# A last phase folded into the expert loop: whole rows are gathered, mixed and scattered into the result

## The chip, the cores and the metric

The kernel runs on one core of a Trainium2 chip. The metric is the time of one execution in microseconds of device time, the median of the timed runs. A core has five engines with an instruction queue each: TensorE (PE), VectorE (DVE), ScalarE (ACT), GpSimd (POOL) and SyncE (SP). DMA transfers are issued here from SyncE's queue (plain ones) and from GpSimd's queue (gathers and scatters by row index).

## The reference, cut to what matters

x has 4 x 1024 rows of 128 numbers. Three steps follow each other, the first and the last with the same weights:

```python
x = x + 0.5 * ffn(layernorm(x))
x = x + attention(layernorm(x))
x = x + 0.5 * ffn(layernorm(x))

def ffn(y):                       # y: layernorm(x), 4096 rows
    eid = argmax(y @ centroids.T)             # one of 8 experts per row
    alpha = sigmoid(sum(y * centroids[eid]))
    yn = (y - mean(y)) * rsqrt(var(y) + EPS)
    h = relu((yn * ln_g[eid] + ln_b[eid]) @ w1[eid] + b1[eid])     # 512 wide
    return y + alpha * (h @ w2[eid] + b2[eid])
```

So a row of the result is x + 0.5 y + 0.5 alpha (h w2 + b2), in which y = x * rstd + shift is the first normalisation of that row.

## The kernel before, in words

Rows lie as 32 tiles of 128 rows. The program is a sequence of phases, each a block that ends with a barrier of all engines: setup, route 0, expert loop 0, the projections q, k, v, attention, route 1, expert loop 1, and the last phase.

A **route phase** (`route_phase`, f = 0 or 1) normalises each row twice (ScalarE writes y, then xn), computes the affinities on TensorE, and finds for each row its place in a list sorted by expert, padded so that a tile of 128 places has one expert: 39 tiles (`SLOTS`), of which 39 x 128 - 4096 = 896 places stay empty. It stores xn to DRAM in 4 chunks (L419) and leaves two index tables, `gather_row` and `scatter_row`. The empty places have scatter indices past row 4095. In route 1 attention's projection is added to x first (L264). At the end VectorE turns the exponential (L408, on ScalarE) into alpha / 2 (L342, L343), while the barrier waits for SyncE to see all rows stored.

An **expert phase** (`expert_phase`) goes over the 39 tiles. For each one GpSimd gathers 128 rows of xn, TensorE transposes them (L614), ScalarE applies ln_g and ln_b (L555), TensorE multiplies by w1 (L618), VectorE adds b1 (L580), TensorE transposes the four blocks (L628), ScalarE applies the ReLU (L565), TensorE multiplies by w2 (L648), VectorE adds b2 into `yo` (L594), GpSimd scatters `yo` into `ys_dram` (L544), where the empty places have rows of their own. GpSimd's order is written out by hand: six gathers first, then, for tile i, the gather of tile i + 6 and the scatter of tile i. The gather waits until the transpose has freed its buffer (four buffers), the scatter waits for `out_ready` of its tile:

```python
for i in range(SLOTS):
    if i + NX + AHEAD - 1 < SLOTS:
        gather(i + NX + AHEAD - 1)
    pool.wait_ge(out_ready, i + 1)
    nc.gpsimd.indirect_dma_start(sh.ys_dram, ...)
```

VectorE's queue takes, per tile, the hidden-layer addition two tiles ahead and then the output addition. ScalarE's takes the ReLU and then the scaling three tiles ahead. TensorE frees an output bank by waiting for `out_ready` of two tiles before. Ahead of and behind its loop VectorE adds 0.5 y to x, four tiles at a time, four times each (`add_half_y`, L599).

After expert loop 1 comes the **last phase** (`last_phase`): SyncE loads the scattered rows back in 4 chunks (L677), VectorE computes x + (alpha / 2) row for 32 tiles (`mix_group`, L668), SyncE stores 8 groups to the result (L693). After expert loop 0 the projections' phase does the same load-back and mix, and that stays.

Of the kernel before, what the change touches and what calls it, by code (L numbers as in the profile page):

```python
# [15 lines left out]
F, E = 512, 8  # L16
# [22 lines left out]
HT = TB // 2  # L39

# [9 lines left out]
def serial(eng, sem):  # L50

    count = [0]

    def link(ins):
        count[0] += 1
        ins.then_inc(sem, 1)
        eng.wait_ge(sem, count[0])
    return link
# [41 lines left out]
def setup_phase(nc, sh, a):  # L100

    with ExitStack() as ctx:
        sem = lambda n: ctx.enter_context(nc.semaphore(n))
        cgb_in = sem("su_cgb")
        pool_step, consts, dve_step = sem("su_pool_step"), sem("su_consts"), sem("su_dve_step")
# [14 lines left out]
        def _(pool):  # L120
            link = serial(pool, pool_step)
# [8 lines left out]
        def _(dve):  # L130
            nc.vector.memset(sh.onesb[:], 1.0).then_inc(dve_fill, 1)
            nc.vector.memset(sh.neg_half[:], -0.5).then_inc(dve_fill, 1)
            nc.vector.memset(sh.ones8[:], 1.0).then_inc(dve_fill, 1)
# [3 lines left out]
            link = serial(dve, dve_step)  # L137
            link(nc.vector.memset(sh.keep[:], 1.0))
            nc.vector.memset(sh.keep[:, :, 0:1], 0.0).then_inc(dve_fill, 1)
            dve.wait_ge(dve_fill, 6)  # L140
# [69 lines left out]
def route_phase(nc, sh, f, a):  # L210
# [5 lines left out]
    with ExitStack() as ctx:  # L216
        sem = lambda n: ctx.enter_context(nc.semaphore(f"r{f}_{n}"))
        sb = lambda n, s, d: ctx.enter_context(nc.sbuf_tensor(f"r{f}_{n}", s, d))
        dve_step, pool_step = sem("dve_step"), sem("pool_step")
# [5 lines left out]
        if f == 0:  # L225
            act_step, fills, consts = sem("act_step"), sem("fills"), sem("consts")
# [3 lines left out]
        hi_times_tile = sem("hi_times_tile")  # L230
        yT = [sb(f"yT{i}", [P, 4 * P], F32) for i in range(2)]
# [23 lines left out]
        def _(dve):  # L255
            link = serial(dve, dve_step)
# [33 lines left out]

            dve.wait_ge(rank_ready, 1)
# [10 lines left out]
            link(nc.vector.tensor_tensor_scan(upto[:], sh.ones8[:], ntiles[:], 0.0, ALU.mult, ALU.add))  # L302
# [38 lines left out]
            dve.wait_ge(exp_ready, 1)  # L341
            link(nc.vector.tensor_scalar(ex[:], sh.half_alpha[:], 2.0, 2.0, ALU.mult, ALU.add))  # L342
            link(nc.vector.reciprocal(sh.half_alpha[:], ex[:]))  # L343

        @blk.gpsimd
        def _(pool):
            link = serial(pool, pool_step)
# [12 lines left out]
        def _(act):  # L360
# [37 lines left out]
            aff_transposed(NG4 - 1)  # L398
            for c in range(NCHUNK - 1):
                rows(1, c, sh.y, sh.xn, xn_ready)  # L400
# [5 lines left out]
            rows(1, NCHUNK - 1, sh.y, sh.xn, xn_ready)  # L406
            act.wait_ge(mx_ready, 1)
            nc.scalar.activation(sh.half_alpha[:], sh.mx[:], ACT.Exp, scale=-1.0).then_inc(exp_ready, 1)  # L408
            if f == 0:
                fill_last(nc, act, serial(act, act_step), sh, fills)  # L410

        @blk.sync
        def _(sp):
            if f == 0:
                load_weights(sp, sh, a)
            dst = sh.xn_dram.rearrange("(t p) d -> p t d", p=P)
# [3 lines left out]
            sp.wait_ge(xn_stored, 16 * NCHUNK)  # L420

# [72 lines left out]
def expert_phase(nc, sh, f):  # L494

    with ExitStack() as ctx:
# [4 lines left out]
        gathered = [sem(f"gathered{k}") for k in range(NX)]  # L501
# [5 lines left out]
        xg = [sb(f"xg{k}", [P, D], F32) for k in range(NX)]  # L507
# [8 lines left out]
        turn = lambda m, k: m * (GT // NX) + k // NX  # L516
        assert AHEAD <= count(True)
# [12 lines left out]
        def _(pool):  # L530

            def gather(i):
                if i >= NX:
                    pool.wait_ge(xT_ps, i - NX + 1)
                nc.gpsimd.indirect_dma_start(xg[i % NX][:], None, sh.xn_dram,  # L535
                                             bass.IndirectOffsetOnAxis(ap=sh.gather_row[:, i:i + 1], axis=0)) \
                  .then_inc(gathered[i % NX], 16)
            for i in range(NX + AHEAD - 1):
                gather(i)
            for i in range(SLOTS):  # L540
                if i + NX + AHEAD - 1 < SLOTS:
                    gather(i + NX + AHEAD - 1)
                pool.wait_ge(out_ready, i + 1)
                nc.gpsimd.indirect_dma_start(sh.ys_dram,  # L544
                                             bass.IndirectOffsetOnAxis(ap=sh.scatter_row[:, i:i + 1], axis=0),
# [767 lines left out]
```

## Time and profile before

| | us |
|---|---|
| timed runs, median of 3 (lowest, highest) | 949.8 (945.92, 949.95) |
| profiled execution, span of the core | 951.7 |
| expert loop 1 with its barriers, in that execution | 115.3 |
| last phase, in that execution | 16.0 |
| busy in the span: TensorE, VectorE, ScalarE, GpSimd | 763.0, 646.2, 494.1, 325.5 |

The profiled execution is one execution, recorded by the hardware profiler; the profile gives its span from the first to the last instruction, and its own time is 951.7 us by that, 1.9 us above the median of the timed runs. A share of busy time is an average over stages with different limits, so the rows below are taken from single stages. "Idle before" is the time an engine stood still ahead of an instruction, with what ended it; "issue" stands for time in which it waited for nothing that the profile shows.

### The profile page before, as it was taken

Reading aid. Unit: us, or ns where it says so; the run is one execution under the profiler, and the core shown is the slowest. Engines: PE = TensorE matmul, PEld = TensorE weight load, DVE = VectorE, ACT = ScalarE, POOL = GpSimd, SP = SyncE. Lnnn points to the kernel's source line nnn. Section 1 sums busy time; section 2 is a strip of 40 time slices with the busy share of each in tenths; the row PEclk is TensorE's granted clock in tenths of the full one; section 3 lists DMA queues with packets and bytes.
Section 4 is the critical chain, followed back from the end, with each engine's and each line's share of the span. In section 5 each row is a group of like instructions: output and inputs, shape, how many; then the busy total and the mean of one; then the engine's idle time right before and its main releaser. Section 6 shows DMA issues by size and latency. Waiting matters only on the chain. (4 is left out here: it accounts for less than half of the span.)

```text
span 951.7 us, 20513 instructions
## 1 busy us (share of the span) xinstructions
PE 763.0 (80%) x5640; PEld 373.7 (39%) x5641; DVE 646.2 (68%) x1614; ACT 494.1 (52%) x747; POOL 325.5 (34%) x392
## 2 busy tenths in 40 slices
PE   2469996383999999799997999988999974499980
PEld 1247774251233323233332333333333352277760
DVE  7744343683977887588876887886888879643433
ACT  7744442481065565456754665565656648244430
POOL 6347774564111211121121112211221124477760
PEclk9769999596598998789988999998999997599995
DMA  9511111345011001101110111011001101211116
GB/s 286 174 50 51 51 51 37 89 137 178 21 38 37 17 25 36 28 19 32 38 37 5 37 38 27 18 33 38 22 21 34 38 2 45 64 51 51 52 42 179
DMA packets 52512, 53.02 MB, mean 56 GB/s; under 512 B 8685, under 2 KB 40593, under 8 KB 52288
## 3 DMA queue, kind: packets, MB, share of 16 engines
q1 hardware_dynamic: 47424, 41.54, 15.1%
q0 software_dynamic: 4992, 10.23, 4.0%
q8 instruction: 57, 0.93, 0.4%
q14 instruction: 39, 0.32, 0.1%
HBM read 33.63 MB, written 18.11 MB: 54 GB/s over the span
## 5 line engine op out<-in xcount | busy, mean ns | idle before, releaser
L1090 DVE TENSOR_REDUCE block_max<-psum 128x4 f32<-128x512 f32 x612 | 396.3, 686 | 92.5 <-PE psum L1158 61.3
L1039 ACT ACTIVATE a_probs<-psum 128x1024 f32<-128x1024 f32 (+1 forms) x320 | 287.4, 940 | 215.4 <-PE psum L1178 214.5
L1152 PE MATMUL psum<-k_op,q_op 64*128 64x128 bf16 (+2 forms) x1360 | 214.0, 277 | 43.7 <-PEq L705 16.2
L1018 POOL TENSOR_SCALAR_AFFINE_SELECT a_probs<-a_probs 128x512 f32<-128x512 f32 x128 | 80.1, 636 | 419.3 <-ACT a_probs L1039 419.3
L1152 PEld LDWEIGHTS psum<-k_op,q_op 64*128 64x128 bf16 x1360 | 86.2, 98 | 247.2 <-DVE block_max L1090 181.5
L1202 PE MATMUL psum<-a_probs,v_aug 128*32 128x512 f32 (+3 forms) x1536 | 166.7, 522 | 0.8
L1178 PE MATMUL psum<-q_op,k_op 64*128 64x512 bf16 (+3 forms) x768 | 139.3, 339 | 8.8 <-issue 8.8
L580 DVE TENSOR_TENSOR e_hid<-psum,b_bc 128x512 f32<-128x512 f32 x78 | 54.0, 692 | 89.3 <-PE psum L618 89.3
L544 POOL DMA_INDIRECT ys_dram<-e_yo,scatter_row x78 | 77.3, 991 | 36.5 <-issue 18.3
L535 POOL DMA_INDIRECT e_xg<-xn_dram,gather_row x78 | 76.5, 981 | 38.4 <-issue 18.3
L648 PE MATMUL psum<-w_sb,e_hT 128*128 x624 | 86.2, 281 | 3.0 <-ACT e_hT L565 3.0
L618 PE MATMUL psum<-w_sb,e_xT 128*128 x156 | 84.6, 625 | 1.6 <-issue 1.5
L648 PEld LDWEIGHTS psum<-w_sb,e_hT 128*128 128x128 f32 x624 | 75.6, 191 | 23.9 <-issue 22.8
L565 ACT ACTIVATE e_hT<-psum 128x512 f32<-128x512 f32 x78 | 46.6, 597 | 70.0 <-PE psum L628 70.0
L555 ACT ACTIVATE e_xT<-psum,cgbT 128x128 f32<-128x128 f32 x78 | 35.7, 458 | 62.2 <-PE psum L614 62.2
L1178 PEld LDWEIGHTS psum<-q_op,k_op 64*128 64x128 bf16 x768 | 44.6, 95 | 37.3 <-issue 33.3
L1158 PE MATMUL psum<-mask_qk,identb 128*128 128x512 bf16 x136 | 58.5, 430 | 0.0
L1202 PEld LDWEIGHTS psum<-a_probs,v_aug 128*32 128x32 f32 x1536 | 34.4, 110 | 42.5 <-issue 39.7
L594 DVE TENSOR_TENSOR e_yo<-psum,b_bc 128x128 f32<-128x128 f32 x78 | 22.8, 292 | 40.9 <-PE psum L648 40.9
L628 PE MATMUL psum<-ident,e_hid 128*128 128x128 f32 x312 | 48.3, 278 | 0.5
L87 POOL TENSOR_TENSOR norm_rstd<-norm_var_eps,neg_half 128x8 f32<-128x8 f32 (+1 forms) x24 | 34.8, 1452 | 37.7 <-DVE norm_var_eps L81 37.4
L95 ACT ACTIVATE y_sb<-x_sb,norm_shift,norm_rstd 128x128 f32<-128x128 f32 x80 | 32.1, 484 | 24.8 <-POOL norm_shift L88 23.1
(142 smaller groups left out, 675.4 us busy)
## 6 DMA issues: line engine op xcount, KB each, us to landing
xn_dram<-att_sb SPq DMA_DIRECT2D x8, 512.0 KB, 3.2
att_sb<-ys_dram SPq DMA_DIRECT2D x8, 512.0 KB, 6.2
q_op<-q_dram SPq DMA_DIRECT2D x36, 96.0 KB
k_op<-k_dram SPq DMA_DIRECT2D x36, 96.0 KB
q_op<-q_dram SPq DMA_DIRECT2D x108, 32.0 KB
k_op<-k_dram SPq DMA_DIRECT2D x108, 32.0 KB
q_dram<-q_parts SPq DMA_DIRECT2D x8, 384.0 KB, 2.9
k_dram<-q_parts SPq DMA_DIRECT2D x8, 384.0 KB, 3.5
```

Of the source, the lines that this page charges most:

```text
L535: nc.gpsimd.indirect_dma_start(xg[i % NX][:], None, sh.xn_dram, bass.IndirectOffsetOnAxis(ap=sh.gather_row[:, i:i + 1], axis=0)) \
L544: nc.gpsimd.indirect_dma_start(sh.ys_dram, bass.IndirectOffsetOnAxis(ap=sh.scatter_row[:, i:i + 1], axis=0), yo[i % NX][:], None).then_inc ...
L580: nc.vector.tensor_tensor(hid[k % 2][:], ps_h[k % 2][:], sh.b1bc[:, bass.ds(e * F, F)], ALU.add).then_inc(h_ready, 1)
L618: nc.tensor.matmul(ps_h[k % 2][:], xT[k % 2][:], sh.w1[:, bass.ds(e, 1), :].rearrange("p o f -> p (o f)"), start=True, stop=True).then_inc ...
L648: ins = nc.tensor.matmul(ps_o[k % 2][:, 0:D], hT[k % 2][:, c * P:(c + 1) * P], sh.w2[:, bass.ds(e[k], 1), c, :].rearrange("p o d -> p (o d)"),
L1018: nc.gpsimd.affine_select(out=block, in_=block, compare_op=ALU.is_ge, fill=0.0, base=0, pattern=[[0, 2], [0, 2], [1, P]], channel_multipli ...
L1039: nc.scalar.activation(probs[u % 2][:, pair, :, cols], scores[pair].rearrange("p (h q) -> p h q", q=QW)[:, :, cols], ACT.Exp, scale=SCALE) ...
L1090: nc.vector.tensor_reduce(places(what), bank.rearrange("p (a q) -> p a q", q=P), axis=AX.X, op=ALU.max).then_inc(ring_empty, 1)
L1152: ins = nc.tensor.matmul(bank[:, col:col + width * P], q_op[g][rows, h // 2, t * P:(t + 1) * P], k_op[g][rows, h // 2, j * P:(j + width) * ...
L1158: ins = nc.tensor.matmul(bank, sh.identb[:], sh.mask_qk[:].rearrange("p a q -> p (a q)"), start=False, stop=True)
L1178: ins = nc.tensor.matmul(scores[pair][:, col:col + width], k_op[g][rows, pair, kt * P:(kt + 1) * P], q_op[g][rows, pair, q0:q0 + width], s ...
L1202: ins = nc.tensor.matmul(o_bank[ADDED * h:ADDED * (h + 1), at:at + width], v_aug[g % 2][:, kt, h, :], probs[u % 2][:, h // 2, h % 2, col:c ...
```

## The change

Route 1 stores rows of 259 numbers (`ROW`) to a new DRAM tensor `row_dram`: the normalised row (128), two residual numbers 1 + 0.5 rstd and 0.5 shift, which GpSimd computes, alpha / 2, which VectorE now computes while it waits for the ranks, and x (128). The first 131 numbers are written into v's buffer, which is free by then and gets a row length of 131 (`XR`). SyncE stores the x parts first, then waits for the residual numbers and for alpha, then stores the row parts. ScalarE's exponential moves up behind the first normalised chunk.

Expert loop 1 gathers whole rows into eight buffers. ScalarE computes the residual `base` = x (1 + 0.5 rstd) + 0.5 shift from the gathered row. VectorE adds b2 into `mixed` and then computes mixed * (alpha / 2) + base into `yo`. GpSimd scatters `yo` straight into the result, with a bound at row 4095 past which nothing is written. `add_half_y` is not called in loop 1, and the last phase is gone. Expert loop 0 computes as before. The semaphores that chain an engine's own steps are now shared over phases.

```diff
+XR = D + 3
+ROW = XR + D
@@ route_phase, VectorE
+            def alpha_of(exp_ready):
+                dve.wait_ge(exp_ready, 1)
+                link(nc.vector.tensor_scalar(ex[:], sh.half_alpha[:], 2.0, 2.0, ALU.mult, ALU.add))
+                link(nc.vector.reciprocal(sh.half_alpha[:] if f == 0 else sh.xrow[:, :, XR - 1], ex[:]))
+                if f == 1:
+                    dve.sem_inc(alpha_ready, 1)
...
+            if f == 1:
+                alpha_of(exp_ready)
             dve.wait_ge(rank_ready, 1)
...
-            dve.wait_ge(exp_ready, 1)
-            link(nc.vector.tensor_scalar(ex[:], sh.half_alpha[:], 2.0, 2.0, ALU.mult, ALU.add))
-            link(nc.vector.reciprocal(sh.half_alpha[:], ex[:]))
+            if f == 0:
+                alpha_of(exp_ready)
@@ route_phase, GpSimd
+                if f == 1 and i == 0:
+                    pool.wait_ge(scale_ready, NCHUNK)
+                    nc.gpsimd.tensor_scalar(sh.xrow[:, :, D], norm.rstd[:], 0.5, 1.0, ALU.mult, ALU.add) \
+                      .then_inc(residual_ready, 1)
+                    nc.gpsimd.tensor_scalar(sh.xrow[:, :, D + 1], norm.shift[:], 0.5, 0.0, ALU.mult, ALU.add) \
+                      .then_inc(residual_ready, 1)
@@ route_phase, ScalarE
             for c in range(NCHUNK - 1):
-                rows(1, c, sh.y, sh.xn, xn_ready)
+                rows(1, c, sh.y, xn, xn_ready)
+                if f == 1 and c == 0:
+                    exponential()
@@ route_phase, SyncE
+                rows = sh.row_dram.rearrange("(t p) d -> p t d", p=P)
+                for c in range(NCHUNK):
+                    sp.wait_ge(x_ready, 2 * c + 2)
+                    sp.dma_start(rows[:, chunk(c), XR:ROW], sh.x[:, chunk(c), :]).then_inc(x_stored, 16)
+                dst, src = rows[:, :, 0:XR], sh.xrow
+                sp.wait_ge(residual_ready, 2)
+                sp.wait_ge(alpha_ready, 1)
             for c in range(NCHUNK):
                 sp.wait_ge(xn_ready, c + 1)
-                sp.dma_start(dst[:, chunk(c), :], sh.xn[:, chunk(c), :]).then_inc(xn_stored, 16)
+                sp.dma_start(dst[:, chunk(c), :], src[:, chunk(c), :]).then_inc(xn_stored, 16)
@@ expert_phase
+        NG_X = 2 * NX if last_ffn else NX
+        xg = [sb(f"xg{k}", [P, ROW if last_ffn else D], F32) for k in range(NG_X)]
@@ expert_phase, GpSimd
-                if i >= NX:
+                if last_ffn:
+                    if i >= NG_X:
+                        pool.wait_ge(out_ready, i - NG_X + 1)
+                        pool.wait_ge(xT_ps, i - NG_X + 1)
+                elif i >= NX:
                     pool.wait_ge(xT_ps, i - NX + 1)
...
+                if last_ffn:
+                    ins = nc.gpsimd.indirect_dma_start(out.rearrange("b t d -> (b t) d"), offsets, yo[i % NX][:], None,
+                                                       bounds_check=N - 1, oob_is_err=False)
+                else:
+                    ins = nc.gpsimd.indirect_dma_start(sh.ys_dram, offsets, yo[i % NX][:], None)
@@ expert_phase, ScalarE
+            def base_of(k, n, uses):
+                act.wait_ge(gathered[k % NG_X], uses * 16)
+                if not isinstance(n, int) or n > NX:
+                    act.wait_ge(out_ready, n - NX)
+                at = xg[k % NG_X]
+                nc.scalar.activation(base[k % NX][:], at[:, XR:ROW], ACT.Identity, bias=at[:, D + 1:D + 2],
+                                     scale=at[:, D:D + 1]).then_inc(base_ready, 1)
             def group(m, first, last):
                 for k in range(count(last)):
+                    if last_ffn:
+                        base_of(k, m * GT + k + 1, turn8(m, k) + 1)
@@ expert_phase, VectorE
+                    if last_ffn:
+                        nc.vector.tensor_tensor(mixed[k % 2][:], ps_o[k % 2][:, 0:D],
+                                                sh.b2bc[:, bass.ds(e[k] * D, D)], ALU.add).then_inc(mixed_ready, 1)
+                        dve.wait_ge(mixed_ready, m * GT + k + 1)
+                        dve.wait_ge(base_ready, m * GT + k + 1)
+                        nc.vector.scalar_tensor_tensor(out=yo[k % NX][:], in0=mixed[k % 2][:],
+                                                       scalar=xg[k % NG_X][:, XR - 1:XR], in1=base[k % NX][:],
+                                                       op0=ALU.mult, op1=ALU.add).then_inc(out_ready, 1)
...
-            add_half_y(range(EARLY))
+            if not last_ffn:
+                add_half_y(range(EARLY))
...
-            add_half_y(range(EARLY, NT // 4))
-            dve.wait_ge(x_half, NT // 4)
+            if not last_ffn:
+                add_half_y(range(EARLY, NT // 4))
+                dve.wait_ge(x_half, NT // 4)
@@ build
-        expert_phase(nc, sh, 1)
-        last_phase(nc, sh, out)
+        expert_phase(nc, sh, 1, out)
```

## Rows read from the trace of the kernel before

**Rows 1.** Busy time of each engine by stage: stretch, length, then the engines, clock, DMA.

```profile
820.40:935.70 115.30, 97.75 (x585) 70.14 (x585) 43.27 (x86) 41.13 (x78) 76.90 (x78) 0.93 0.17 45
935.70:951.70 16.00, 0.00 (x0) 0.00 (x0) 8.49 (x32) 0.00 (x0) 0.00 (x0) 0.50 0.95 263
```

**Rows 2.** The chain that ended last: start, length, what.

```profile
935.67 4.53 DMA att_sb<-ys_dram
```

**Rows 3.** Timeline at the end of expert loop 1: start, length, instructions.

```profile
923.89 0.97 POOL L544 DMA_INDIRECT ys_dram<-e_yo,scatter_row  x1 [1.36 <-DVE e_yo L594]
...
925.86 2.49 DVE L599 SCALAR_TENSOR_TENSOR x_sb<-y_sb,x_sb 128x512 f32<-128x512 f32 x4
926.22 1.16 POOL L544 DMA_INDIRECT ys_dram<-e_yo,scatter_row  x1 [1.36 <-DVE e_yo L594]
```

**Rows 4.** Sequencer instructions that close expert loop 1: durations in ns, start in us.

```profile
L496 POOLq COMPARE_BRANCH  x1: 38/38/38, 928.8 to 928.8; - x1
L496 POOLq DRAIN  x1: 6428/6428/6428, 929.0 to 929.0; - x1
L496 SPq EVENT_SEMAPHORE  x1: 17/17/17, 935.6 to 935.6; - x1
```

**Rows 5.** GpSimd in the loop, grouped by line, 850 to 880 us.

```profile
L544 POOL DMA_INDIRECT ys_dram<-e_yo,scatter_row x12 | 11.9, 988 | 3.7 <-issue 3.7
L535 POOL DMA_INDIRECT e_xg<-xn_dram,gather_row x12 | 11.6, 969 | 3.7 <-issue 3.4 <-PE psum L614 0.3
```

**Rows 6.** Timeline, first output and first scatter of the loop.

```profile
832.10 0.29 DVE L594 TENSOR_TENSOR e_yo<-psum,b_bc 128x128 f32<-128x128 f32 x1 [0.38 <-PE psum L648]
...
832.67 1.00 POOL L544 DMA_INDIRECT ys_dram<-e_yo,scatter_row  x1 [2.40 <-DVE e_yo L594]
```

**Rows 7.** Timeline from the last gather to the last output.

```profile
913.52 0.97 POOL L535 DMA_INDIRECT e_xg<-xn_dram,gather_row  x1 [0.30 <-issue]
...
914.79 0.99 POOL L544 DMA_INDIRECT ys_dram<-e_yo,scatter_row  x1 [0.30 <-issue]
...
917.13 0.33 PE L614 MATMUL psum<-ident,e_xg 128*128 128x128 f32 x1
...
925.65 0.29 DVE L594 TENSOR_TENSOR e_yo<-psum,b_bc 128x128 f32<-128x128 f32 x1 [2.04 <-PE psum L648]
```

**Rows 8.** Timeline at the start of expert loop 1.

```profile
820.49 2.50 DVE L599 SCALAR_TENSOR_TENSOR x_sb<-y_sb,x_sb 128x512 f32<-128x512 f32 x4 [0.55 <-PEq L216]
821.17 1.59 POOL L535 DMA_INDIRECT e_xg<-xn_dram,gather_row  x1 [7.50 <-SPq L496]
823.07 0.96 POOL L535 DMA_INDIRECT e_xg<-xn_dram,gather_row  x1 [0.31 <-issue]
```

**Rows 9.** The mix of 128x128 tiles, all of them: ns least, median, most.

```profile
L668 DVE SCALAR_TENSOR_TENSOR x_sb<-att_sb,half_alpha,x_sb x64: 339/347/1241, 174.1 to 948.4; 128x128 f32<-128x128 f32 x64
```

**Rows 10.** ScalarE and VectorE in the loop, grouped by line, 850 to 880 us.

```profile
L565 ACT ACTIVATE e_hT<-psum 128x512 f32<-128x512 f32 x12 | 7.2, 597 | 10.5 <-PE psum L628 10.5
L555 ACT ACTIVATE e_xT<-psum,cgbT 128x128 f32<-128x128 f32 x12 | 5.5, 458 | 7.0 <-PE psum L614 7.0
...
L580 DVE TENSOR_TENSOR e_hid<-psum,b_bc 128x512 f32<-128x512 f32 x12 | 8.3, 692 | 13.2 <-PE psum L618 13.2
```

**Rows 11.** DMA issues: count, KB each, median us from issue to landing.

```profile
xn_dram<-att_sb SPq DMA_DIRECT2D x8, 512.0 KB, 3.2
...
e_xg<-xn_dram,gather_row POOLq DMA_INDIRECT x78, 2.5
```

**Rows 12.** Timeline of VectorE in route 1.

```profile
803.40 0.69 DVE L293 TENSOR_TENSOR_SCAN r_cum<-keep,psum 128x256 f32<-128x256 f32 x1 [0.92 <-PE psum L480]
...
819.37 0.18 DVE L342 TENSOR_SCALAR r_ex<-half_alpha 128x32 f32<-128x32 f32 x1
819.58 0.35 DVE L343 RECIPROCAL half_alpha<-r_ex 128x32 f32<-128x32 f32 x1
```

**Rows 13.** SyncE's sequencer behind its wait for the stored rows, both route phases.

```profile
L216 SPq COMPARE_BRANCH  x2: 33/36/38, 51.0 to 819.0; - x2
```

More of the change, by code:

```diff
@@ L47, with __init__, serial @@
     pass
-def serial(eng, sem):
-    count = [0]
+class Steps:
+    def __init__(self, sem):
+        self.sem, self.count = sem, 0
+def serial(eng, steps):
     def link(ins):
-        count[0] += 1
-        ins.then_inc(sem, 1)
-        eng.wait_ge(sem, count[0])
+        steps.count += 1
+        ins.then_inc(steps.sem, 1)
+        eng.wait_ge(steps.sem, steps.count)
     return link
@@ L398, in _, with exponential @@
             aff_transposed(NG4 - 1)
+            xn = sh.xn if f == 0 else sh.xrow[:, :, 0:D]
+            def exponential():
+                act.wait_ge(mx_ready, 1)
+                nc.scalar.activation(sh.half_alpha[:], sh.mx[:], ACT.Exp, scale=-1.0).then_inc(exp_ready, 1)
             for c in range(NCHUNK - 1):
-                rows(1, c, sh.y, sh.xn, xn_ready)
+                rows(1, c, sh.y, xn, xn_ready)
+                if f == 1 and c == 0:
+                    exponential()
             if f == 0:
@@ L405, in _ @@
               .then_inc(hi_parts, 1)
-            rows(1, NCHUNK - 1, sh.y, sh.xn, xn_ready)
-            act.wait_ge(mx_ready, 1)
-            nc.scalar.activation(sh.half_alpha[:], sh.mx[:], ACT.Exp, scale=-1.0).then_inc(exp_ready, 1)
+            rows(1, NCHUNK - 1, sh.y, xn, xn_ready)
             if f == 0:
-                fill_last(nc, act, serial(act, act_step), sh, fills)
+                exponential()
+                fill_last(nc, act, serial(act, sh.act_steps), sh, fills)
         @blk.sync
@@ L491, in _, with expert_phase @@
             ins.then_inc(inverse_ready, 1)
-def expert_phase(nc, sh, f):
+def expert_phase(nc, sh, f, out=None):
     with ExitStack() as ctx:
@@ L500, in expert_phase @@
         NX = 4
-        gathered = [sem(f"gathered{k}") for k in range(NX)]
+        gathered = [sem(f"gathered{k}") for k in range(2 * NX if f == 1 else NX)]
         scattered = [sem(f"scattered{k}") for k in range(NX)]
@@ L506, in expert_phase @@
         EARLY = 4
-        xg = [sb(f"xg{k}", [P, D], F32) for k in range(NX)]
+        last_ffn = f == 1
+        NG_X = 2 * NX if last_ffn else NX
+        xg = [sb(f"xg{k}", [P, ROW if last_ffn else D], F32) for k in range(NG_X)]
+        if last_ffn:
+            base = [sb(f"base{k}", [P, D], F32) for k in range(NX)]
+            mixed = [sb(f"mixed{k}", [P, D], F32) for k in range(2)]
+            base_ready, mixed_ready = sem("base_ready"), sem("mixed_ready")
         yo = [sb(f"yo{k}", [P, D], F32) for k in range(NX)]
@@ L542, in _ @@
                     gather(i + NX + AHEAD - 1)
-                pool.wait_ge(out_ready, i + 1)
-                nc.gpsimd.indirect_dma_start(sh.ys_dram,
-                                             bass.IndirectOffsetOnAxis(ap=sh.scatter_row[:, i:i + 1], axis=0),
-                                             yo[i % NX][:], None).then_inc(scattered[i % NX], 16)
+                scatter(i)
             for k in range(NX):
@@ L612, in transpose_rows @@
             def transpose_rows(k, gathers):
-                pe.wait_ge(gathered[k % NX], gathers)
-                nc.tensor.transpose(ps_x[k % 2][:, 0:P], xg[k % NX][:], sh.ident[:]).then_inc(xT_ps, 1)
+                pe.wait_ge(gathered[k % NG_X], gathers)
+                nc.tensor.transpose(ps_x[k % 2][:, 0:P], xg[k % NG_X][:, 0:D], sh.ident[:]).then_inc(xT_ps, 1)
             def first_product(e, k, n):
@@ L677, in load_back @@
         sp.dma_start(sh.xn[:, chunk(c), :], src[:, chunk(c), :]).then_inc(back[c], 16)
-def last_phase(nc, sh, out):
-    with ExitStack() as ctx:
-        sem = lambda n: ctx.enter_context(nc.semaphore(f"l_{n}"))
-        back, x_ready, stored = [sem(f"back{c}") for c in range(NCHUNK)], sem("x_ready"), sem("stored")
-        blk = ctx.enter_context(nc.Block())
-        @blk.sync
-        def _(sp):
-            load_back(nc, sp, sh, back)
-            dst = out.rearrange("b (t p) d -> p (b t) d", p=P)
-            for g in range(NT // 4):
-                sp.wait_ge(x_ready, g + 1)
-                sp.dma_start(dst[:, 4 * g:4 * g + 4, :], sh.x[:, 4 * g:4 * g + 4, :]).then_inc(stored, 16)
-            sp.wait_ge(stored, 16 * (NT // 4))
-        @blk.vector
-        def _(dve):
-            for g in range(NT // 4):
-                mix_group(nc, dve, sh, g, back, x_ready)
 def qkv_phase(nc, sh):
@@ L758, in _ @@
         def _(pool):
-            link = serial(pool, pool_step)
+            link = serial(pool, sh.pool_steps)
             def third(g):
@@ L1254, in build @@
         sh.expert_loads, sh.attn_loads = sem("expert_loads"), sem("attn_loads")
-        sh.x, sh.y, sh.v = [sb(n, [P, NT, D], F32) for n in ("x_sb", "y_sb", "v_sb")]
+        sh.x, sh.y = [sb(n, [P, NT, D], F32) for n in ("x_sb", "y_sb")]
+        sh.v = sb("v_sb", [P, NT, XR], F32)
+        sh.xrow = sh.v
         sh.att = sb("att_sb", [P, (B + 1) * TB, D], F32)
```

53 lines of the change are left out of this document (33 added, 20 removed).

## The prediction

> **What bounds the kernel now.** I read the stage table first [rows 1]: the second expert loop takes 115.3 us and the last phase 16.0 us, in which TensorE, ScalarE and GpSimd do nothing. The chain of work that ended last [rows 2] begins only after the loop's barrier: the load-back of the scattered rows, then the mix on VectorE, then the stores. So the last phase is on the path with its whole length. The end of the loop in the timeline [rows 3] and in the sequencers' rows [rows 4] shows what stands between loop and last phase: the last scatter is issued at 926.22, GpSimd's queue gets past its waits for the landings at 928.8, and then its DRAIN takes 6.43 us until the barrier opens at 935.6. That DRAIN closes the expert phase, not the last phase, so it is no part of the 16.0 us. It stays, and becomes the end of the kernel.
>
> Inside the loop GpSimd sets the pace. A gather takes 0.97 us and a scatter 0.99 us, each with about 0.3 us ahead of it that is put down to issue [rows 5]: 2.57 us for the pair. The scatters bear it out: first at 832.67 [rows 6], another at 914.79 [rows 7], 32 pairs later, so (914.79 - 832.67)/32 = 2.57 us. After the last gather TensorE sets the pace: the last scatters are 926.22 - 923.89 = 2.33 us apart [rows 3]. So TensorE has 0.24 us of slack per tile while gathers are issued, and none behind them.
>
> **The change, part by part.** The sum is made against the profiled span, 951.7 us. The median of the timed runs is 949.8, 1.9 below it, so I take the saving off the median.
>
> *The last phase goes: -16.0 us* [rows 1]. With it go the load-back, 32 mixes and 8 stores. What ends the kernel is then the barrier that opened at 935.6.
>
> *The eight additions of half y go* (L599). The last four ended at 928.35, before GpSimd's queue came to its branch at 928.8 [rows 3, 4], so they were hidden behind the landing of the last scatter. That scatter, though, took 1.16 us beside them and the one before 0.97 [rows 3]: -0.2. The first four ran while the first gather of the loop was issued: 1.59 us, against 0.96 for the next, which started 0.08 us after they ended [rows 8]. Either it was slow because of them or because it was the first: between -0.6 and 0, I take -0.3.
>
> *VectorE writes a tile in two steps.* Before, one addition from PSUM of 0.29 us [rows 6]. After, the same addition into another buffer, a wait for it, and a multiply-add of 128x128 that takes about 0.35 us where the kernel has one [rows 9]; with 0.04 for the wait the scatter is released 0.4 us later. VectorE is idle 13.2/12 = 1.1 us per tile ahead of the hidden-layer addition alone [rows 10], so no work behind it is pushed past its time. A later release costs only where a scatter waits for it: at the start, where the first scatter followed the first output (832.10 + 0.29, then 832.67 [rows 6]) and all of GpSimd's sequence follows from there, +0.4; and behind the last gather, where the last scatter again follows the last output (925.65, then 926.22 [rows 3, 7]), +0.4.
>
> *ScalarE makes the residual* (one 128x128 activation per tile, about the 0.46 us of the one that is there). It stands ahead of the ReLU of its tile, where ScalarE is idle 10.5/12 = 0.9 us per tile [rows 10]: nothing. Were that idle time taken otherwise, the ReLU and TensorE would be late by up to 0.46 us per tile, of which 0.24 would still be hidden behind GpSimd.
>
> *The gathered rows grow from 512 to 1036 bytes, in eight buffers.* Eight buffers with the same six gathers ahead add no wait that lasts: the new condition asks for an output that the scatter before it on the queue has already waited for. A gather lands 2.5 us after its issue with 64 KB, and a plain store of 512 KB in 3.2 [rows 11]; 130 KB lies between, so 0 to +0.7 later; the rows are of odd length, so I take +0.3. It shows at the first gather, before TensorE can start, and after the last (913.52, TensorE takes it at 917.13 [rows 7]): +0.6 in all. In between a gather is six tiles ahead.
>
> *GpSimd's own time per pair* is the term that decides, since 32 pairs follow each other without cover. No row shows a gather of longer rows or a scatter with a bound. Below: nothing, because a DMA handles 128 rows before and after, and gather and scatter, which have only this in common, differ by 0.02 us. Above: time that grows with the bytes, 0.97 x (1036/512 - 1) = +0.99 us per pair. I am near the lower end for both, +0.02, for the second wait. To this comes the new multiply-add, which reads two tensors from SBUF as L599 does. Beside L599 a scatter took 0.19 us longer over 1.16 us [rows 3], the first gather perhaps 0.64 longer over 1.59 [rows 8]; for 0.35 us of multiply-add that is 0.35 x 0.17 = 0.06 to 0.35 x 0.40 = 0.14. I take 0.06, since the first gather may have its own reason. Together 0.08 x 32 = +2.6 (bounds 0 and 31.7).
>
> The Trainium skill, SBUF — State Buffer, section "SBUF: two separate sides", speaks against the change here: it calls the port pair that VectorE and GpSimd share an exclusive lock, held for the whole instruction, and counts VectorE instructions with two SBUF inputs among its holders (against GpSimd work that reads SBUF). The rows on L599 show something milder: the scatter was finished in 1.16 us while 2.49 us of such instructions ran [rows 3]. By the rule each of the multiply-adds would stop GpSimd; what that makes here is the second rival.
>
> *The route phase ahead of it.* The two VectorE steps on alpha leave the end (the last, 0.35 us, ended at 819.93) for the 0.92 us in which VectorE waits for the rank product [rows 12]; they take 0.56, and fit. Of the 0.56 us gained, SyncE decides how much counts: it got past its wait for the last row store at 819.0 [rows 13], and the barrier let the next phase start at 820.49 [rows 8]. It has some 0.4 us of room, and the store now writes pieces of 524 bytes with a stride of 1036. Unchanged landing: -0.56; a doubled landing of 3.2 us [rows 11]: 3.2 later at SyncE, which is +1.8 past the old barrier. I take 0. The four stores of x are ready one after the other while the projections run, well ahead of the first row store, on a queue that has nothing else then; GpSimd's two small steps lie between two normalisations that are not needed until ScalarE has done all affinities. I take both at nothing; without that cover it is some tenths of a microsecond, once.
>
> Sum: -16.0 - 0.2 - 0.3 + 0.4 + 0.4 + 0.6 + 2.6 + 0 = -12.5 us, so 949.8 - 12.5 = **937.3 us**.
>
> **Rivals.** *First, GpSimd pays by the byte.* Then 32 x 0.99 = 31.7 us instead of nothing for the longer gathers: 937.3 + 31.7 = 969 us, slower. It decides from (12.5 + 2.6)/32 = 0.47 us per pair on. For it speaks that no gather of another size is in the trace; against it, that gathers and scatters cost the same though one is read and the other written by index. A dear bound check on the scatter would look the same. Chance 0.09.
>
> *Second, the shared port as a lock.* Every multiply-add stops GpSimd for its 0.35 us: 32 x 0.35 = 11.2 us instead of 1.9, which gives 946.6 us, no change that counts. For it, the slow first gather; against it, the scatter of 1.16 us. Chance 0.07.
>
> *Third, the DRAIN grows.* It was 6.43 us after 78 GpSimd DMAs; if it follows the bytes, which grow by half, it takes 3.2 us more, 940.5; if it follows the gathers' bytes alone, 6.4 more, 943.7. It would be hidden by nothing. Chance 0.08.
>
> *Fourth, VectorE and ScalarE get onto TensorE's path.* If the 0.4 and the 0.46 us both lengthen its 2.33 us, a tile takes 3.19 us against the 2.65 that GpSimd needs by my sum; 39 x 0.54 = 21 us, 958 us, slower. The idle times of both engines speak against it. Chance 0.03.
>
> **How the numbers follow.** My forecast has 0.70, with a range of its own of 934 to 941: 3.4 lower with the unknown terms at their lower ends (2.6 of the pairs, 0.6 of the landings, 0.3 of the first gather, some of the route), 3.5 higher with the first gather's ratio for the multiply-adds (+2.6) and a route phase that is later. 0.03 stay for what I have not seen. The range that should hold the time 8 times in 10 goes from 932, which takes in the spread of the runs before (945.92 to 949.95), to 947, which takes in the second and third rivals. What can be told from no change is 0.5%, 4.7 us, so faster means below 945.1. The forecast and the third rival are faster (0.78), and I add 0.04 for partial versions of the second and of the rest: 0.82. Same: 0.07. Slower: the first rival, most of the fourth: 0.11.
>
> **What would show it.** Right: the second expert phase ends the profile, with a POOL DRAIN of about 6.4 us as its last long row; the pair of GpSimd DMAs in its loop at 2.6 to 2.7 us; the first scatter 0.4 us further from the first output's addition than before; the multiply-add at 0.35 us; ScalarE's new activation inside the idle time ahead of the ReLU; the barrier ahead of the loop within a microsecond of its old time. Wrong: a gather of well over 1 us (first rival); pairs at 2.9 us whose DMA rows lengthen where a multiply-add runs (second); a DRAIN of 9 us or more (third); scatters that wait for VectorE throughout the loop (fourth).

## The result and the profile after

The changed kernel takes 937.05 us (median of 4 runs, 934.01 to 938.96) against 949.33 for the kernel before beside it, 12.3 us less: ratio 0.985, 95% interval 0.9802 to 0.9898. The forecast was 937.3.

The spans of the two profiles (933.6 and 951.7) differ by more, 18.1 us, since in the profile of before the phases ahead of route 1, whose work the change does not touch, took 5.5 us longer. So I compare the *rear*: from route 1's first transposition (764.09 in the changed kernel, 769.58 before) to the span's end. It goes from 182.1 to 169.5 us, -12.5.

The second expert loop with its barriers, and its end alone, as stages (stretch, length, busy time of PE, PEld, DVE, ACT, POOL, clock, DMA share, GB/s):

```profile
814.40:933.60 119.20, 100.54 (x585) 70.42 (x585) 52.17 (x117) 56.20 (x117) 78.23 (x78) 0.93 0.23 62
926.85:933.60 6.75, 0.00 (x0) 0.00 (x0) 0.00 (x0) 0.00 (x0) 0.00 (x0) 0.50 0.00 1
```

It took 115.3 us before, and the 16.0 us behind it are gone [rows 1]. The timeline and the sequencers' rows of its end, which answer to [rows 3, 4]:

```profile
922.69 0.29 DVE L664 TENSOR_TENSOR e_mixed<-psum,b_bc 128x128 f32<-128x128 f32 x1 [1.65 <-PE psum L728]
923.02 0.35 DVE L668 SCALAR_TENSOR_TENSOR e_yo<-e_mixed,e_xg,e_base 128x128 f32<-128x128 f32 x1
924.17 0.98 POOL L594 DMA_INDIRECT out<-e_yo,scatter_row  x1 [1.35 <-DVE e_yo L668]
...
L536 POOLq DRAIN  x1: 6535/6535/6535, 926.9 to 926.9; - x1
```

The DRAIN is the kernel's end. The last scatter follows VectorE's last operation not by 0.28 us, as before, but by 924.17 - 923.37 = 0.80. The start of the loop in the timeline [rows 6, 8], with a like gap in front of the first scatter (827.77 - 826.88 = 0.89):

```profile
815.08 1.12 POOL L586 DMA_INDIRECT e_xg<-row_dram,gather_row  x1 [6.91 <-SPq L536]
816.51 0.96 POOL L586 DMA_INDIRECT e_xg<-row_dram,gather_row  x1 [0.30 <-issue]
...
826.21 0.29 DVE L664 TENSOR_TENSOR e_mixed<-psum,b_bc 128x128 f32<-128x128 f32 x1 [0.38 <-PE psum L728]
826.53 0.35 DVE L668 SCALAR_TENSOR_TENSOR e_yo<-e_mixed,e_xg,e_base 128x128 f32<-128x128 f32 x1
827.77 1.02 POOL L594 DMA_INDIRECT out<-e_yo,scatter_row  x1 [4.06 <-DVE e_yo L668]
```

In between, grouped by line, 845 to 875 us [rows 5, 10]:

```profile
L586 POOL DMA_INDIRECT e_xg<-row_dram,gather_row x12 | 11.9, 996 | 3.7 <-issue 3.0 <-DVE e_yo L668 0.3 <-PE psum L694 0.3
L594 POOL DMA_INDIRECT out<-e_yo,scatter_row x11 | 11.4, 1035 | 3.4 <-issue 2.1 <-PE psum L694 0.9 <-DVE e_yo L668 0.3
...
L634 ACT ACTIVATE e_hT<-psum 128x512 f32<-128x512 f32 x12 | 7.2, 597 | 5.7 <-PE psum L708 5.7
L623 ACT ACTIVATE e_base<-e_xg 128x128 f32<-128x128 f32 x12 | 5.8, 483 | 0.0
```

GpSimd's 0.3 us gaps are still there, so it still sets the pace; the pair takes 2.6 to 2.7 us. ScalarE's new activation came out of the idle time ahead of its ReLU (10.5 us before, 5.7 now). DMA issues and landings [rows 11], then the end of route 1: VectorE's last operation [rows 12] and SyncE's sequencer behind its wait for the stored rows, both route phases [rows 13]:

```profile
row_dram<-v_sb SPq DMA_DIRECT2D x4, 524.0 KB, 4.9
...
e_xg<-row_dram,gather_row POOLq DMA_INDIRECT x39, 2.8
...
813.64 0.20 DVE L356 TENSOR_TENSOR scatter_row<-r_row,r_tr 128x39 int32<-128x39 f32 x1
...
L222 SPq COMPARE_BRANCH  x2: 33/36/38, 49.8 to 813.8; - x2
```

TensorE begins the loop at the lower of its two clock levels, 1.2 GHz (granted clock 0.50), in both kernels, and waits for the first gather. The stretches from the first gather to the rise of its clock, first the kernel before, then the changed one:

```profile
821.17:829.29 8.12, 4.14 (x7) 1.70 (x8) 2.50 (x5) 1.37 (x3) 6.33 (x6) 0.50 0.16 40
815.08:823.80 8.72, 4.96 (x10) 2.24 (x11) 0.87 (x2) 1.75 (x4) 6.80 (x7) 0.50 0.34 91
```

### The profile page after: what moved, and what is told of

Its sections match the earlier page's. It is cut to its first block and busy times, and to the rows that moved or that the text cites. A ratio compares the mean times of both kernels' runs of the same rounds, so it can differ in the third digit from the quotient of the medians.

```text
span 933.6 us, 20631 instructions
## 1 busy us (share of the span) xinstructions
PE 748.6 (80%) x5594; PEld 371.8 (40%) x5641; DVE 646.3 (69%) x1612; ACT 509.0 (55%) x786; POOL 327.0 (35%) x394
## 5 line engine op out<-in xcount | busy, mean ns | idle before, releaser
L594 POOL DMA_INDIRECT out<-e_yo,scatter_row x39 | 39.8, 1021 | 20.3 <-DVE e_yo L668 10.2
L586 POOL DMA_INDIRECT e_xg<-xn_dram,gather_row x39 | 38.3, 981 | 19.3 <-issue 9.4
L597 POOL DMA_INDIRECT ys_dram<-e_yo,scatter_row x39 | 38.6, 991 | 18.2 <-DVE e_yo L672 9.3
L586 POOL DMA_INDIRECT e_xg<-row_dram,gather_row x39 | 38.4, 985 | 18.5 <-issue 7.6
```

Of the source, the lines that this page charges most:

```text
L586: nc.gpsimd.indirect_dma_start(xg[i % NG_X][:], None, sh.row_dram if last_ffn else sh.xn_dram, bass.IndirectOffsetOnAxis(ap=sh.gather_row[ ...
```

## The experiments

Each ran beside the kernel before (medians 946 to 951 us in the four calls). A timed median moves by some 3 us here: attention alone, with the same code in all, took 529.5 to 539.1 us in the profiles, from its first matmul to route 1's first transposition. So the rear is what separates the theories. "Rear" below is its change in the profile, against the changed kernel unless another is named.

| run | median us | ratio (95%) | rear us |
|---|---|---|---|
| e1_no_last | 936.14 | 0.982 (0.976, 0.988) | -15.8 against before |
| e2_no_bound | 931.46 | 0.980 (0.975, 0.985) | -2.7 |
| e3_port | 937.37 | 0.982 (0.975, 0.988) | +3.7 |
| e4_long_rows | 935.64 | 0.985 (0.979, 0.991) | +2.8 |
| e5_half_scatters | 931.34 | 0.977 (0.970, 0.984) | -5.6 |
| e6_base_early | 937.87 | 0.985 (0.977, 0.992) | -0.8 |
| e7_ten_ahead | 931.15 | 0.977 (0.969, 0.985) | -5.7 |
| e8_bound_once | 934.75 | 0.983 (0.976, 0.990) | -1.8 |
| e9_drain_early | 925.54 | 0.979 (0.975, 0.983) | -4.4 |
| e10_no_drain | 929.53 | 0.982 (0.978, 0.985) | -6.9 |
| e11_together | 920.75 | 0.972 (0.968, 0.975) | -12.7 |
| e12_before_no_drain | 939.33 | 0.991 (0.988, 0.994) | -6.7 against before |

**The last phase alone.** The kernel before without it.

```diff
-        last_phase(nc, sh, out)
```

> The kernel before without its last phase (the result is left unwritten; all else as before). Theory: the whole gain of the change is this phase, so the time falls by its 16.0 us, to 949.3 - 16.0 = 933.3 us, 3.7 us below the changed kernel, which is the price of the rest of the change; the profile ends with the expert loop's barrier behind a POOL DRAIN of 6.4 us. Rival: part of the 16.0 us is spent elsewhere when the phase goes (a longer end of the program, a longer DRAIN), and the gain is then well under 16; the change would have had to win the difference elsewhere.

The median missed that by 2.8 us; this profile had the longest attention of all (539.1). The rear is 15.8 us shorter and ends 9.4 us behind the last scatter with a DRAIN of 6.43: the last phase was on the path with its whole length, and the DRAIN was not part of it.

**The bound.** The changed kernel's scatter without a bound, into `ys_dram`: two things at once, since the destination changes too.

```diff
-                    ins = nc.gpsimd.indirect_dma_start(out.rearrange("b t d -> (b t) d"), offsets, yo[i % NX][:], None,
-                                                       bounds_check=N - 1, oob_is_err=False)
+                    ins = nc.gpsimd.indirect_dma_start(sh.ys_dram, offsets, yo[i % NX][:], None)
```

> The changed kernel whose second loop scatters without a bound, into the DRAM tensor that the first loop also uses (the result is left unwritten). Theory: the bound makes each scatter 0.03 us longer (1.02 against 0.99) and puts a register step between the wait and the DMA, some 0.5 us wherever a scatter waits for its tile: scatters back at 0.99, the first scatter 0.5 us nearer to its output, the last one too; 32 x 0.03 + 2 x 0.5 = 2.0 us, 935.0 us. Rival: the longer scatters and the late release come from the destination or from the multiply-add ahead of them: scatter rows stay at 1.02, the release stays as late, 937 us.

Rear -2.7: the 32 pairs go from 84.00 to 82.62 us (0.9 by the scatter, whose median falls from 1.019 to 0.990, and 0.4 by fewer of the collisions that the next run is about), and a waiting scatter starts 0.28 us behind VectorE again. The timeline at its first scatter:

```profile
823.78 0.35 DVE L667 SCALAR_TENSOR_TENSOR e_yo<-e_mixed,e_xg,e_base 128x128 f32<-128x128 f32 x1
824.41 1.00 POOL L594 DMA_INDIRECT ys_dram<-e_yo,scatter_row  x1 [3.44 <-DVE e_yo L667]
```

**The shared port.** An extra 128x512 addition with two inputs from SBUF per tile, behind the multiply-add.

```diff
...
+                        nc.vector.tensor_tensor(spare[k % 2][:], sh.b1bc[:, 0:F], sh.b1bc[:, F:2 * F], ALU.add) \
+                          .then_inc(spare_done, 1)
```

> The changed kernel with one more VectorE addition of two SBUF tensors of 128x512 per tile of the second loop, behind the multiply-add, into a spare buffer. Theory, from the rows of the changed kernel: a GpSimd DMA is held only if such an instruction is running some 0.13 us after the DMA's start, until that instruction ends; so most DMA rows stay at 0.975 and 1.02 us, and single ones are longer by up to 0.56 us, by the time the addition still has to run at that instant; if the phases fall at random that is 2 x 0.69/2.62 x 0.28 = 0.15 us per pair, 5 us in all (0 to 10, since the phases are not random). Rival 1, a lock for the whole of each instruction: 0.69 us per pair, 22 us. Rival 2, a slowdown in proportion (0.17 us for each us beside such an instruction): all rows that overlap with it are longer, none by more than 0.12 us, 4 us in all.

All of the +3.7 is in the pairs (84.00 to 87.73). Three places in the timelines, two of this kernel, then one of the changed one:

```profile
838.04 1.02 POOL L595 DMA_INDIRECT out<-e_yo,scatter_row  x1 [0.30 <-issue]
838.05 0.35 DVE L671 SCALAR_TENSOR_TENSOR e_yo<-e_mixed,e_xg,e_base 128x128 f32<-128x128 f32 x1
838.32 0.68 DVE L674 TENSOR_TENSOR e_spare<-b_bc 128x512 f32<-128x512 f32 x1
...
866.55 0.68 DVE L674 TENSOR_TENSOR e_spare<-b_bc 128x512 f32<-128x512 f32 x1
866.73 1.36 POOL L587 DMA_INDIRECT e_xg<-row_dram,gather_row  x1 [0.30 <-DVE e_yo L671]
```

```profile
848.67 0.35 DVE L668 SCALAR_TENSOR_TENSOR e_yo<-e_mixed,e_xg,e_base 128x128 f32<-128x128 f32 x1
...
848.79 1.13 POOL L594 DMA_INDIRECT out<-e_yo,scatter_row  x1 [0.30 <-issue]
```

A VectorE operation with two inputs from SBUF that started before the DMA and still runs 0.13 us into it lengthens it by what is left: in the second place it ends at 867.23, 0.50 us in, and the gather takes 0.39 longer than its 0.975; in the third, 0.23 us in, 0.11 over 1.019. Operations that end by 0.13 us cost nothing, and one that starts within 0.1 us ahead of the DMA or behind its start leaves the DMA alone (in the first place both operations run beside a scatter of 1.02 us) and sometimes takes longer itself (0.38 to 0.41 for 0.35). So neither of my forms holds: not a lock for the whole row (39 x 0.69 = 27 us at the most), nor a share. Within the pairs the excesses of this run add up to some 4.3 us, those of the changed kernel to 0.7.

**The bytes.** Rows of 1804 bytes instead of 1036: SyncE stores more of x behind each row.

```diff
-ROW = XR + D
+ROW = XR + 2 * D + D // 2
...
```

> The changed kernel with rows of 1804 bytes instead of 1036 (x is stored one and a half times more behind each row; the added numbers are gathered and not used). Theory: GpSimd pays by the row, so gathers stay at 0.975 us, and only the landing is later by some tenths of a microsecond at the start and behind the last gather: 937 to 938 us. Rival: by the byte, 0.975 x (1804/1036 - 1) = 0.72 us per pair more, 32 x 0.72 = 23 us, 960 us. The added stores of x may also delay the last row store; the theory expects the barrier ahead of the loop within 0.5 us of its old place relative to the phase's start.

The gather's median is 0.978, the 32 pairs 84.06: GpSimd does not pay by the byte. What grows is the landing (2.5 us in the kernel before, 2.8, here 3.3). From the first gather to the first output it is +1.3 us: 0.5 until TensorE takes the first gather, and 0.8 behind that, where TensorE stays at the lower clock level for 10.9 us from the first gather on (granted 0.50 from 813.01 to 823.91), against 8.7. And, where I expected under 0.5, it is +1.2 in route 1, where the row stores land in 10.9 us instead of 4.9.

**The closing DRAIN.** First the changed kernel without the odd tiles' scatters:

```diff
             def scatter(i):
                 pool.wait_ge(out_ready, i + 1)
+                if last_ffn and i % 2:
+                    pool.sem_inc(scattered[i % NX], 16)
+                    return
```

> Changed kernel that leaves out the scatters of the odd tiles in the second expert loop (their rows of the result are not written). Two questions. (1) What the DRAIN behind the last scatter, 6.54 us, follows: if it empties something per transfer it should fall with the transfers of the loop, 58 instead of 78, to about 4.8 us; if it is a fixed price of GpSimd's end of a phase it stays at 6.4 to 6.5. I expect it fixed, since it was 6.43 with and without the bound. (2) What bounds the loop: if it is GpSimd's issue time, the pairs get shorter; with 19 scatters fewer GpSimd would need only 32 gathers and 16 scatters, about 62 us for the 84.0, so the next engine takes over, and from TensorE's own work of a tile I estimate 2.3 us a tile, 74 us for the 32, a stage 9 to 11 us shorter. If GpSimd is not the bound the 32 stay at about 84.

My theory of a fixed price fell. Sequencer row of its end, behind 59 transfers instead of 78:

```profile
L536 POOLq DRAIN  x1: 4879/4879/4879, 925.5 to 925.5; - x1
```

That is (6.43 - 4.88)/19 = 0.082 us a transfer, and next to nothing besides. With GpSimd relieved, tiles follow each other at 2.3 to 2.9 us, 2.44 in the mean, not at the 2.3 that I had estimated, and the rear gains 5.6 us instead of 9 to 11. Then a second DRAIN ahead of the fifth scatter from the end, and after that no closing DRAIN at all:

```diff
+                if last_ffn and i == SLOTS - 5:
+                    pool.drain()
                 scatter(i)
```

> Changed kernel with one more DRAIN of GpSimd, ahead of the fifth scatter from the end, where GpSimd has 1.3 us a tile to spare. With half the scatters left out the closing DRAIN took 4.88 us behind 59 indirect transfers, 6.43 behind 78: about 0.08 us a transfer and 0.3 to 0.4 at nothing. Theory: it counts the transfers since the last DRAIN. Then the early one, behind 73, takes about 6.1 us from 914.1 of the changed kernel's time line, the last five scatters follow at 1.3 us each and end no more than 1.3 us later than now, and the closing DRAIN takes 0.3 to 0.8 us: the stage is 4 to 5 us shorter, about 932.5. Rival: a DRAIN takes its time from the phase as a whole, or from all transfers issued, or is a price of the end of a phase; then the closing one still takes over 6 us and the stage is 1 us longer.

```diff
-        blk = ctx.enter_context(nc.Block())
+        blk = ctx.enter_context(nc.Block(no_gpsimd_drain=last_ffn))
```

> Changed kernel whose second expert loop ends without GpSimd's DRAIN; GpSimd still waits for all the scatters' arrivals, so the result is complete. Theory: the DRAIN is the last thing on the path of the kernel's end and hides nothing, so its 6.5 us go, less up to 0.2 us: stage 6.3 to 6.6 us shorter, about 930.5. Rival: the time is work that has to be done at the program's end anyway (the next thing that GpSimd or the end of the program does takes 6 us); then the time stays at 937.

With the early one (sequencer rows, then timeline):

```profile
L605 POOLq DRAIN  x1: 8278/8278/8278, 906.0 to 906.0; - x1
...
L536 POOLq DRAIN  x1: 465/465/465, 923.0 to 923.0; - x1
```

```profile
907.22 1.01 POOL L594 DMA_INDIRECT out<-e_yo,scatter_row  x1 [0.30 <-issue]
915.07 1.07 POOL L594 DMA_INDIRECT out<-e_yo,scatter_row  x1 [6.84 <-issue]
```

The early DRAIN runs from the scatter's end at 908.23 to 914.27, 6.04 us for 73 transfers; the closing one takes 0.47 for five. So a DRAIN counts the transfers since the one before. The rear's -4.4 is in the expected range; that the median is 7 us below the expected 932.5 has its main part ahead of the rear, where attention took 3.8 us less in this profile than in the changed kernel's. Without the closing DRAIN, last scatter to end is 2.89 us instead of 9.46; the rest of that run's -6.9 is fewer collisions in the pairs.

**What the releases and the gathers cost.** One operation instead of two behind the second product:

```diff
...
+                        nc.vector.scalar_tensor_tensor(out=mixed[k % 2][:], in0=sh.b2bc[:, bass.ds(e[k] * D, D)],
+                                                       scalar=xg[k % NG_X][:, XR - 1:XR], in1=base[k % NX][:],
...
+                        nc.vector.scalar_tensor_tensor(out=yo[k % NX][:], in0=ps_o[k % 2][:, 0:D],
+                                                       scalar=xg[k % NG_X][:, XR - 1:XR], in1=mixed[k % 2][:],
```

> Changed kernel with the two VectorE operations of a tile rearranged: the product of alpha and the second bias plus the base, all from SBUF, is made before the second product is there, and one operation from PSUM remains behind it (the kernel computes the same sum). Theory: the two waiting scatters, the first and the last, are each released one VectorE operation earlier, 0.29 to 0.35 us, so 0.6 to 0.7 us in all, and the 32 pairs between stay where GpSimd holds them, within 0.5 us of 84.0, with the collisions falling on other transfers. Rival: the two-input operation now falls on the gathers' or scatters' starts more often and the pairs lengthen by 1 us or more (each collision cost up to 0.11 us), which would eat the gain.

Rear -0.8, too little for the median. It is about the size expected, but only 0.4 of it lies at the first and the last scatter; the other 0.4 is in the pairs (83.57), where the collisions take 0.2 us instead of 0.7. Ten gathers ahead instead of six:

```diff
-        NG_X = 2 * NX if last_ffn else NX
+        NG_X = 3 * NX if last_ffn else NX
+        LEAD = 10 if last_ffn else NX + AHEAD - 1
...
```

> Changed kernel whose second expert loop gathers 10 tiles ahead instead of 6, into 12 buffers. In the profile of the changed kernel GpSimd has six gathers behind it and then waits 3.8 us for the first scatter's tile, and it idles again between the last seven scatters, about 4.5 us in all, since they wait for the tiles. Theory: GpSimd's issue time is the bound between, so four gathers moved into the first idle time come out of the pairs: four times 1.28 us less 1.3 us that do not fit before the first scatter, and the last eleven scatters run at their tiles' pace of 2.3 us. I expect 4 to 6 us less than the changed kernel, about 932. Rival: the gathers are not what the pairs are bound by and the scatters follow the tiles' pace throughout; then nothing changes, within 0.5 us. The first scatter may come up to 1.3 us later.

Rear -5.7, in the expected range. And the bound (4095) in a register:

```diff
+                bound = pool.alloc_register('bound')
+                pool.reg_mov(bound, N - 1)
...
-                                                       bounds_check=N - 1, oob_is_err=False)
+                                                       bounds_check=bound, oob_is_err=False)
```

> Changed kernel in which the bound of the scatters (1,999-like constant, number of rows less one) is put into a GpSimd register once at the head of the loop, instead of by each scatter. Theory: the register move that each scatter carries is what takes the wait and starts the scatter 0.5 us later than a scatter without it (0.79 us behind the tile's last operation instead of 0.28). With the move gone the first and the last scatter come 0.5 us earlier each, and the 38 gaps shrink by the move's share: together 1.0 to 1.5 us of the 2.6 that leaving out the bound gave. Rival: the time lies in the bound itself, in the scatter's own preparation; then the first and last release stay at 0.79 to 0.89 and the stage within 0.3 us.

Sequencer row of the changed kernel's scatter line, then this kernel's first scatter in the timeline:

```profile
L594 POOLq MOVE  x39: 29/29/41, 826.9 to 923.4; - x39
```

```profile
822.87 0.35 DVE L672 SCALAR_TENSOR_TENSOR e_yo<-e_mixed,e_xg,e_base 128x128 f32<-128x128 f32 x1
823.50 1.02 POOL L598 DMA_INDIRECT out<-e_yo,scatter_row  x1 [3.34 <-DVE e_yo L672]
```

In the changed kernel the move starts when VectorE ends (826.88), the scatter 0.89 us behind that end. With no move there, 0.28, at both ends of the loop. The scatter keeps its 1.02 us, so these go with the bound itself or with the destination; no run here tells the two apart. Rear -1.8, more than the expected 1.0 to 1.5: 1.2 at the first and the last scatter, 0.3 by fewer collisions in the pairs, and 0.4 behind the last scatter, where the DRAIN starts 0.3 us sooner and takes 6.43 us instead of 6.54.

**Together, and what is not the change's.** The edits of e6, e7, e8 and e10, and the first expert loop, too, ends without the DRAIN; then the kernel before with both loops ending without it.

> The changed kernel with all that paid: ten gathers ahead, the operation from SBUF made early, the bound in a register once, and both expert loops ending without GpSimd's DRAIN. Worked out from the single runs' stages: ten ahead 5.7 us; the DRAIN of the second loop 6.6; the release of the last scatter 0.5 from the bound and 0.3 from the early operation, while the first scatter is held by the gathers and gains nothing; the DRAIN of the first loop, for which all engines wait from 161.6 to 168.2 in the changed kernel's profile, another 6.4. Together 19 to 20 us: about 918, ratio to the kernel before about 0.966. Rival: with GpSimd free earlier the tail is bound by the tiles, and ten ahead gives less in this company, or the second phase after the first loop waits for something else instead of the DRAIN; then 924 or more.

> The kernel before with both expert loops ending without GpSimd's DRAIN. In its profile the second loop's DRAIN takes 6.43 us ahead of the last phase. Theory (the DRAIN is a price of the loops that the change neither took away nor brought): both go, 6.4 to 6.6 us each, 12.5 to 13 us in all, about 936, as far below the kernel before as the changed kernel is. Rival: the last phase's loads or the next phase's start need that time anyway; then only one of them is gained, about 943.

The first gives 920.75 us, the fastest kernel here, 2.7 above the expectation. Its rear is 12.7 shorter (5.7 + 6.6 + 0.5 + 0.3 = 13.1 expected), and the first loop, from its first gather to its barrier, 6.3. What that loop's DRAIN had to do is done by the projections' closing one, 7.83 us instead of 1.44, beside other engines' work:

```profile
L771 POOLq DRAIN  x1: 7828/7828/7828, 212.6 to 212.6; - x1
```

In the kernel before, both are gained in the profile (6.7 in the rear; 7.2 ahead of attention, 0.6 of it before the first loop's end). What the second loop's DRAIN had to do is done by the last phase's, 6.43 us beside the load-back. But the median falls by only 8.8 us (interval 5.8 to 11.6), less than the 12.5 expected. Attention took 536.2 us in both of these profiles, within what others show; whether it gives something back when it starts earlier stays open.

## Why the prediction was right

What was right is the path: the last phase stood on it with its whole length, 16.0 us, and the rest of the change cost little beside that. That the two sums agree to 0.1 us is luck: the steps ahead of the last phase miss by -0.6, +0.8, -0.7, +0.3 and +0.3, and these cancel. The median's 0.3 us from the forecast is luck too, with runs from 934.01 to 938.96. By the prediction's own steps, before to after, in us:

| stretch | predicted | measured |
|---|---|---|
| route 1 to the first gather | 0 | -0.6 (51.59 to 51.00) |
| first gather to first scatter | -0.3 + 0.3 + 0.4 | +1.2 (11.50 to 12.68) |
| 32 pairs | +2.6 | +1.9 (82.12 to 84.00) |
| 33rd scatter to the last | +0.3 + 0.4 | +1.0 (11.43 to 12.40) |
| last scatter to the barrier | -0.2 | +0.1 (9.38 to 9.46) |
| last phase | -16.0 | -16.0 |
| sum | -12.5 | -12.5 |

*The last phase and the DRAIN:* shown by e1. The DRAIN that I let stay is a price by the transfer (e5, e9), and as there are 78 before and after, it grew by 0.1 only (6.43 to 6.54); the third rival falls, since bytes do not enter (6.54 with rows of 1804 bytes too, e4). Why it took 6.54 here and 6.43 in e7 and e8 is open.

*The release of the two waiting scatters* was the step that was mis-sized: 0.4 each, measured 1.0 at the start (0.57 to 1.56 us from VectorE's first output operation to the scatter) and 0.9 at the end. The two operations take what I said; missing was the register move for the bound, 0.6 and 0.5 us on the path of the two scatters that wait (e8; e2 shows the same).

*The pairs* came out smaller than the sum, and of other parts: of 1.9 us, 1.0 is the scatter's row (0.987 to 1.019 us, with the bound or the destination, e2), 0.2 the gather's (0.968 to 0.975) and 0.7 are collisions, where I had 0.06 x 32 = 1.9 for the multiply-add and 0.02 x 32 = 0.6 for the rest. The first rival is refuted by e4. The second asked for 0.35 us per pair and got 0.02. The Trainium skill, SBUF — State Buffer, section "SBUF: two separate sides", has an exclusive lock for the whole instruction; the rows of e3 agree as far as a transfer's start is concerned (0.39 us lost to an operation 0.50 us in), and disagree beyond it: an operation that starts behind that is not seen by a DMA row of 1 us.

*Route 1:* the alpha steps moved into the wait, and all of the 0.56 that I had called possible came, where I took 0. The row store, at 4.9 us against 3.2, took nothing away: SyncE got past its wait at 813.8, and VectorE's last operation ended at 813.84, where the alpha steps used to follow. *L599:* the last scatter's 0.2 came back as predicted (1.16 to 0.98), but the stretch behind it did not shrink, since the DRAIN and the wait ahead of it took 0.1 us more each; the first gather fell from 1.59 to 1.12, 0.47 against my 0.3. *Landings:* 2.5 to 2.8 in the median, as estimated, but they cost less where they were to count: 0.2 us at the first gather, and behind the last one TensorE waits 3.69 us from its issue instead of 3.61. *The first tile* has a term that the sum lacks: from TensorE's first transposition to the first output it takes 0.4 us more (8.20 instead of 7.75), nearly all of it in two steps of TensorE, the second tile's product with w1 (1.97 us instead of 1.77) and the four transpositions behind it (0.87 instead of 0.60), which start while its granted clock is still 0.50 (until 823.80) and there ran at 1.00 for the most part (from 829.29). *ScalarE's activation:* hidden, so the fourth rival did not come.

## What to carry to other kernels

A phase that only reloads, mixes and stores is worth its full length when nothing runs beside it; what decides is the price on the engine that paces the loop, here transfers of GpSimd, which cost by the issue and not by the byte (rows of 512 to 1804 bytes here). Put constants of such a transfer into a register ahead of the loop, and use the idle time of the pacing engine at the loop's ends for gathers further ahead. Look at the DRAIN that closes a phase: it grows by 0.08 us with each of GpSimd's transfers, and if their arrivals are waited for anyway, it can be left out or moved to where the engine idles.

## What the hardware showed that was not expected

GpSimd's DRAIN takes 0.082 us for each transfer since the last one (0.47 us behind 5, 4.88 behind 59, 6.04 behind 73, 6.43 behind 78), and what is left out is paid at the next one of the program (7.83 instead of 1.44); behind the last loop of e10 none follows, and the 6.6 us are gone. A VectorE operation with two inputs from SBUF lengthens an indirect DMA only if it started at least 0.1 us ahead of it and still runs 0.13 us after its start. Its row is as long for 512, 1036 and 1804 bytes a row (0.97 to 0.98 us) while the landing goes from 2.5 to 3.3; the Trainium skill, Perfetto Trace Analysis, section "DMA Instruction — SWDGE (GPSIMD)", says that such a row ends when the descriptors are written and not when the data has moved, and these rows agree. A bound given as a number starts a scatter that waits 0.5 to 0.6 us later, and one in a register does not (e8).
